# Half of the expert weights loaded and split during the tokenizer, the other half in attention

**Profile.** How to read it: one execution, slowest core, us unless ns; L and a number is a source line. 1 busy time by engine, 2 the same in 40 slices (tenths; PEclk the granted TensorE clock), 3 DMA queues, 4 the chain that set the end, 5 groups by cost and what they waited for, 6 DMA issues and landing times. The chain is left out here.

```text
span 1014.7 us, 28191 instructions
## 1 busy us (share of the span) xinstructions
PE 929.0 (92%) x9079; PEld 776.3 (77%) x9080; DVE 653.0 (64%) x1810; ACT 530.0 (52%) x1058; POOL 242.9 (24%) x291
## 2 busy tenths in 40 slices
PE   2999799999998999999998779999999999999996
PEld 2787567777776777777776678889899899889875
DVE  4222677888888888888886545555555555555543
ACT  1232578888787878788876404233233333323331
POOL 4000000022222211122222331233223223224322
PEclk9899799999999999999997879999999999999999
DMA  4122111232223222322232242223223323322310
GB/s 89 54 66 74 32 53 52 74 86 79 90 85 94 82 75 70 92 81 79 82 90 75 73 130 74 48 39 58 47 43 59 48 43 58 49 43 46 45 28 2
DMA packets 70189, 65.56 MB, mean 65 GB/s; under 512 B 19772, under 2 KB 63734, under 8 KB 70006
## 3 DMA queue, kind: packets, MB, share of 16 engines
q1 hardware_dynamic: 51286, 47.30, 17.0%
q0 software_dynamic: 18272, 16.98, 9.7%
q10 hardware_dynamic: 576, 0.56, 0.2%
HBM read 37.87 MB, written 27.73 MB: 65 GB/s over the span
## 5 line engine op out<-in xcount | busy, mean ns | idle before, releaser
L1575 ACT ACTIVATE hg<-ps,b1s 128x256 f32<-128x256 f32 (+1 forms) x312 | 115.5, 452 | 261.6 <-PE ps L1734 261.6
L1734 PE MATMUL ps<-xs,ws 128*128 128x256 bf16 (+1 forms) x1872 | 199.4, 263 | 2.6 <-issue 1.9
L1734 PEld LDWEIGHTS ps<-xs,ws 128*128 x1872 | 171.5, 98 | 26.4 <-issue 4.7
L1749 PE MATMUL ps<-ws,hs 128*128 x1680 | 189.7, 273 | 0.0
L1749 PEld LDWEIGHTS ps<-ws,hs 128*128 128x128 bf16 x1680 | 163.8, 98 | 19.3 <-issue 0.3
L821 POOL TENSOR_TENSOR rstd<-var_e,minus_half 125x2 f32<-125x2 f32 x33 | 25.6, 776 | 439.9 <-DVE var_e L931 439.8
L1691 POOL DMA_INDIRECT out<-yt,target x70 | 113.9, 1628 | 48.1 <-issue 48.1
L671 ACT ACTIVATE p<-ps 125x752 f32<-125x752 f32 x128 | 102.1, 797 | 19.3 <-PE ps L1220 17.8
L1625 DVE CAST hs<-hg 128x1024 bf16<-128x1024 f32 (+1 forms) x78 | 49.9, 640 | 83.4 <-ACT hg L1575 83.1
L687 ACT ACTIVATE qs<-ps 2x500 fp32r<-2x500 f32 x128 | 74.0, 578 | 31.9 <-PE ps L1252 30.1
L1627 DVE TENSOR_TENSOR hs<-hg,hs 128x1024 bf16<-128x1024 f32 (+1 forms) x78 | 87.1, 1116 | 2.7
(11 more groups left out here) (220 smaller groups left out, 1582.7 us busy)
## 6 DMA issues: line engine op xcount, KB each, us to landing
wraw<-in_L_ffn_w SPq DMA_DIRECT2D x128, 128.0 KB
tile_in<-rows SPq DMA_DIRECT2D x31, 272.0 KB, 3.1
h_ln<-acc SPq DMA_DIRECT2D x17, 250.0 KB
acc<-ws SPq DMA_DIRECT2D x16, 250.0 KB
h_new<-acc SPq DMA_DIRECT2D x16, 250.0 KB
out<-h_new SPq DMA_DIRECT2D x16, 250.0 KB
out<-yt,target POOLq DMA_INDIRECT x70, 4.1
tile_in<-rows SPq DMA_DIRECT2D x8, 136.0 KB, 2.1
```

Of the source, the lines that this page charges most:

```text
L1575: ins = act.activation(hg[u][:, j, 0:n * 128], hidden(j)[:, 0:n * 128], ACT.Gelu, bias=b1s[:, bass.ds(e, 1), j])
L1734: mm = pe.matmul(hidden(j)[:, 0:m * 128], w, xs[u][:, c, xp, 0:m * 128], start=n == 0, stop=n == 3 * DC - 1)
L1749: mm = pe.matmul(ps[:, BY + u, t * D:(t + 1) * D], hs[u][:, j, hp, t * 128:(t + 1) * 128], w, start=j == 0 and hp == 0 and wp == 0, stop=j ...
```

**Starting point.**

| | us |
|---|---|
| median of three runs | 1018.81 |
| lowest and highest run | 1017.4, 1021.61 |
| profiled execution, its own time | 1016.59 |
| span of its profile | 1014.7 |
| TensorE busy in the span | 929.0 |
| VectorE busy | 653.0 |
| ScalarE busy | 530.0 |

**Computes.**

```python
h = tok(x)                                   # silu(x_cat W_h + b_h) W_o + b_o + x_cat W_r + b_r
h = h + attn(layernorm(h))                   # causal, 16 heads of 16
x = layernorm(h)
probs = softmax(x @ router_w + router_b)
topv, topi = top_k(probs, 2)
gates = sum(one_hot(topi, E) * topv[..., None], axis=-2)
for e in range(E):
    y = gelu(x @ w1[e] + b1[e]) @ w2[e] + b2[e]
    out = out + gates[..., e:e + 1] * y
return h + out
```

**Patch.** 32 of the 64 parts (experts 0 to 3) are now loaded, cast and subtracted in the tokenizer, four a pass, through four buffers: three regions of `os` and `p`, which lie idle until attention, and `wraw`. The loads for the first pass stand in the block before the tokenizer; those of a later pass are issued behind the stores of the pass before it. In attention a batch takes the parts of the other half in its steps 0 and 1; its steps 2 and 3 have none. On the DMA queue of SyncE the residual's load now stands between a batch's two parts, and no longer behind the second. The tiles, the matmuls and the expert stage are as before.

```diff
@@ -437,9 +437,21 @@
 
         wraw = sb("wraw", [128, 2, D], F32)
         w_loaded, w_high, w_low = sem("w_loaded"), sem("w_high"), sem("w_low")
+        stage_rows = (os_[:, 0:NG, :].rearrange("p g n -> p (g n)"), os_[:, :, :].rearrange("p g n -> p (g n)")[:, 2 * D:4 * D],
+                      setup_part[:, 3 * BS * 2 - 2 * D:3 * BS * 2])
+        stage = [t[:, 0:2 * D].rearrange("p (w d) -> p w d", w=2) for t in stage_rows] + [wraw[:, :, :]]
+        stage_loaded = [sem(f"stage_loaded{j}") for j in range(NG)]
+        stage_high, stage_low = sem("stage_high"), sem("stage_low")
+        EARLY = E
         w1_rows = w1.rearrange("e (c p) f -> (e c) p f", p=128)
         w2_rows = w2.rearrange("e (j p) d -> (e j) p d", p=128)
         ws_parts = ws[:, :, :, :, :, :, :].rearrange("p e c w d s n -> p (e c) w d s n")
+
+        def stage_part(sp, e, j):
+            sp.dma_start(stage[j][:, 0, :], w1_rows[bass.ds(e, 1), :, j * D:(j + 1) * D]
+                         .rearrange("o p f -> (o p) f")).then_inc(stage_loaded[j], 16)
+            sp.dma_start(stage[j][:, 1, :], w2_rows[bass.ds(NG * e + j, 1), :, :]
+                         .rearrange("o p f -> (o p) f")).then_inc(stage_loaded[j], 16)
 
         def w_part(b, d, s):
             return ws_parts[:, bass.ds(b, 1), :, d, s, :].rearrange("p o w n -> p (o w) n")
@@ -476,6 +488,8 @@
                 sp.wait_ge(masks_made, 1)
                 for m in (*unit.values(), *mask["q"], *mask["k"]):
                     sp.dma_start(m[LOW:128, :, :], m[0:LOW, :, :]).then_inc(masks_copied, 16)
+                for j in range(NG):
+                    stage_part(sp, 0, j)
                 sp.wait_ge(tok["zero_out"], 16)
                 sp.wait_ge(ccol_in, 64)
                 sp.wait_ge(masks_copied, 16 * 6)
@@ -606,49 +620,62 @@
                     sp.wait_ge(x2_ready, b)
                     load_res(sp, b)
 
-                def load_part(b, d):
-
-                    if not (isinstance(b, int) and b == 0 and d == 0):
-                        sp.wait_ge(w_low, NG * b + d)
-                    sp.dma_start(wraw[:, 0, :], w1_rows[bass.ds(b, 1), :, d * D:(d + 1) * D]
+                def load_part(b, hb, odd, d):
+
+                    if isinstance(b, int) and b == 0 and d == 0:
+                        sp.wait_ge(stage_low, NG * EARLY)
+                    else:
+                        sp.wait_ge(w_low, 2 * b + d)
+                    at, col = EARLY + hb, 2 * odd + d
+                    sp.dma_start(wraw[:, 0, :], w1_rows[bass.ds(at, 1), :, col * D:(col + 1) * D]
                                  .rearrange("o p f -> (o p) f")).then_inc(w_loaded, 16)
-                    sp.dma_start(wraw[:, 1, :], w2_rows[bass.ds(NG * b + d, 1), :, :]
+                    sp.dma_start(wraw[:, 1, :], w2_rows[bass.ds(NG * at + col, 1), :, :]
                                  .rearrange("o p f -> (o p) f")).then_inc(w_loaded, 16)
 
-                def batch(b):
-
-                    load_part(b, 0)
-                    load_part(b, 1)
+                def batch(b, hb, odd):
+
+                    load_part(b, hb, odd, 0)
                     residual(b - 1)
-                    load_part(b, 2)
-                    load_part(b, 3)
+                    load_part(b, hb, odd, 1)
                     keep(b - 1)
+
+                def store_and_stage(e):
+                    for u in range(2):
+                        tokens(e, (u,))
+                        for j in (2 * u, 2 * u + 1):
+                            sp.wait_ge(stage_low, 4 * e + j + 1)
+                            stage_part(sp, e + 1, j)
 
                 tokens = tok["main_sync"](sp)
                 h_stored = tok["h_stored"]
-                tokens(0)
+                store_and_stage(0)
                 sp.wait_ge(h_stored[0], 16)
                 load_ln(sp, 0)
                 load_res(sp, 0)
                 with sp.Fori(1, 5) as e:
-                    tokens(e)
+                    store_and_stage(e)
                 sp.wait_ge(h_stored[1], 16)
                 ahead(-1)
-                for e in range(5, E):
-                    tokens(e)
+                for e in range(5, E - 1):
+                    store_and_stage(e)
+                tokens(E - 1)
                 for u in range(2):
                     sp.wait_ge(h_stored[u], 16 * E)
                 ahead(0)
-                for d in range(NG):
-                    load_part(0, d)
+                for d in range(2):
+                    load_part(0, 0, 0, d)
                 ahead(1)
-                for d in range(NG):
-                    load_part(1, d)
+                for d in range(2):
+                    load_part(1, 0, 1, d)
                 keep(0)
-                with sp.Fori(2, LAST) as b:
-                    ahead(b)
-                    batch(b)
-                batch(LAST)
+                ahead(2)
+                batch(2, 1, 0)
+                with sp.Fori(0, (LAST - 3) // 2) as k:
+                    ahead(2 * k + 3)
+                    batch(2 * k + 3, k + 1, 1)
+                    ahead(2 * k + 4)
+                    batch(2 * k + 4, k + 2, 0)
+                batch(LAST, LAST // 2, 1)
                 residual(LAST)
                 keep(LAST)
                 sp.wait_ge(pad_laid, 1)
@@ -661,10 +688,14 @@
 
             @block.scalar
             def _(act):
-                def round_w(b, d):
-                    n = NG * b + d
+                def round_w(b, hb, odd, d):
+                    n = 2 * b + d
                     act.wait_ge(w_loaded, 32 * n + 32)
-                    act.copy(w_part(b, d, 0), wraw[:, :, :]).then_inc(w_high, 1)
+                    act.copy(w_part(EARLY + hb, 2 * odd + d, 0), wraw[:, :, :]).then_inc(w_high, 1)
+
+                def round_stage(e, j):
+                    act.wait_ge(stage_loaded[j], 32 * e + 32)
+                    act.copy(w_part(e, j, 0), stage[j]).then_inc(stage_high, 1)
 
                 def exps(n, g, q):
                     act.wait_ge(st_ps, 2 * n + q + 1)
@@ -733,7 +764,14 @@
                         act.wait_ge(scattered, 64 * (b - 1))
                     normalise(h_new, 1, pay[u], x2_ready)
 
-                tokens = tok["main_scalar"](act)
+                silu = tok["main_scalar"](act)
+
+                def tokens(e, first=False, only=(0, 1)):
+                    for u in only:
+                        silu(e, first, (u,))
+                        for j in (2 * u, 2 * u + 1):
+                            round_stage(e, j)
+
                 tokens(0, True)
                 with act.Fori(1, 5) as e:
                     tokens(e)
@@ -865,10 +902,15 @@
                     dve.scalar_tensor_tensor(out=out, in0=r, scalar=factor, in1=src,
                                              op0=ALU.mult, op1=ALU.add).then_inc(done, 1)
 
-                def split_w(b, d):
-                    dve.wait_ge(w_high, NG * b + d + 1)
-                    dve.tensor_tensor(w_part(b, d, 1), wraw[:, :, :], w_part(b, d, 0),
-                                      ALU.subtract).then_inc(w_low, 1)
+                def split_w(b, hb, odd, d):
+                    dve.wait_ge(w_high, 2 * b + d + 1)
+                    dve.tensor_tensor(w_part(EARLY + hb, 2 * odd + d, 1), wraw[:, :, :],
+                                      w_part(EARLY + hb, 2 * odd + d, 0), ALU.subtract).then_inc(w_low, 1)
+
+                def split_stage(e, j):
+                    dve.wait_ge(stage_high, 4 * e + j + 1)
+                    dve.tensor_tensor(w_part(e, j, 1), stage[j], w_part(e, j, 0), ALU.subtract
+                                      ).then_inc(stage_low, 1)
 
                 def split_q(m, g):
                     dve.wait_ge(q_round, m + 1)
@@ -1009,7 +1051,14 @@
                         dve.wait_ge(scattered, 64 * b)
                     dve.tensor_copy(slot[:, :, :], slotf[:, :, :]).then_inc(slots_ready[u], 1)
 
-                tokens = tok["main_vector"](dve)
+                store_tokens = tok["main_vector"](dve)
+
+                def tokens(e, first=False):
+                    for u in range(2):
+                        store_tokens(e, first, (u,))
+                        for j in (2 * u, 2 * u + 1):
+                            split_stage(e, j)
+
                 dve.memset(ps[:, BO_, 0:S], 0.0)
                 tokens(0, True)
                 for k in range(2):
@@ -1082,19 +1131,18 @@
                             gates(b - 2, u)
                         if d == 3 and back2:
                             place(b - 2, u, before == 2)
-                        if not (last and d == 3):
-                            split_w(b, d)
+                        if d < 2:
+                            split_w(b, hb, u, d)
 
                 for b in range(5):
-                    body(b, b % 2, b, False)
+                    body(b, b % 2, b, False, b // 2)
                 with dve.Fori(0, (LAST - 5) // 2) as k:
-                    body(2 * k + 5, 1, 5, False)
```

(29 more changed lines are left out.)

**Outcome.** The kernel now needs 4.2% more time.

The changed kernel takes 1062.2 us (median of 4 runs, 1058.4 to 1064.52) against 1018.11 us of the kernel before (with a fourth run, of 1016.39 us, beside the three above): a ratio of 1.0423, 95% interval 1.0397 to 1.045. It is 4% slower. The span of its profile is 1059.1 us, 44.4 us longer.

What follows compares the result with a forecast made beforehand. The prediction took TensorE to set the pace in tokenizer and attention. From 1018.8 us, +3.5 at the start, -8 in attention and -0.5 in the last batch gave 1013.8, called 1013.5 us, range 1007 to 1021.

Steps and rivals of the forecast that it cites:

- The casts and subtractions fit beside TensorE in the tokenizer.: Tokenizer: per 8 us pass, four casts of 0.6 us and four subtractions of 0.7 us fit beside busy TensorE.
- Attention gains 8 us.: Attention: moving one of two subtractions out of the batch removes TensorE's waits for VectorE's maxima, counted as -8 us.
- TensorE's wait for VectorE's maxima: Attention: 0.6 us every batch, 7.9 us in 360 us, about 9 us over the stage; the source of the gain.
- The wait for cs: Attention: 0.6 us, on a chain TensorE, ScalarE, VectorE in a batch's first step, whose weight part stays; forecast to stay.
- It ends slower if the second part's load lands late.: Attention: load behind the residual's holds ScalarE some 0.6 us a batch; about 1023 to 1028 us; slower given 0.09.
- The start costs 3.5 us.: Before the tokenizer: eight more loads at 0.62 us take 5.0 us, 1.7 us of it elapsing anyway; counted +3.5 us.
- The last batch gains 0.5 us: Last attention batch: one cast and one subtraction fewer near its end, counted as -0.5 us.

**Why the prediction was wrong.**

**The main cause.** The kernel got slower because ScalarE, which works in order, stands at casts whose data has not landed. In attention the change put the load of a batch's second weight part behind the load of the residual on SyncE's queue; with that one order undone the kernel took 1026.5 us in place of 1062.2, and with that order alone put into the kernel before it took 1046.5 us in place of 1018.4. In the tokenizer the casts of a pass wait for loads that can start only when the pass before is subtracted, and SiLU, the tokenizer's activation, stands behind them on ScalarE, with TensorE waiting for it: casting one pass later took the tokenizer from 85.3 to 72.5 us. With both mended the kernel took 1019.9 us, not to be told from the 1018.4 of the kernel before.

**"The casts and subtractions fit beside TensorE in the tokenizer."** This step failed. It added up busy times: to about 2 us of work on either engine in a pass of 8 us came 2.4 us of casts on ScalarE and 2.8 us of subtractions on VectorE. They do fit by that count (with the casts one pass later and the old order of loads in attention the tokenizer took 70.5 us, as before). What it left out is when each load can begin and who stands behind it. One buffer for each part, filled once a pass, leaves the load only the time from the subtraction, which follows TensorE's result, to the next cast, which comes a sequence ahead of that result. In the pass with the longest wait, the subtraction ended at 47.26 us and the cast of the next parts could begin at 57.58 us: 10.3 us, more than a whole pass of 8 us. ScalarE waited 39.9 us in all at these casts, and the tokenizer took 14.9 us more: 9.4 us in which TensorE stood idle, and 5.5 us by which its matmuls, as many as before, were busy longer at a lower mean clock (0.93, not 0.96).

**"Attention gains 8 us."** This term was right in direction, and the closeness of its size is in part luck. With the residual's load put back behind both weight loads, attention (from the first to the last batch's copy of v) took 419.2 us in place of 425.8, a gain of 6.6 us. But TensorE's wait for VectorE's maxima, which was to go, fell from 8.7 to 4.9 us over these batches, and another wait of TensorE, for the exponentials in `p`, rose from 6.1 to 8.8 us. TensorE's idle time fell by 3.3 us; the other 3.3 us are as many matmuls, busy for less time at a granted clock of 1.00 in place of 0.99, which the term did not have. (The wait for cs stayed, as forecast: 8.6 us over these batches either way.) With the casts of the tokenizer one pass later as well, the gain was 4.9 us. And the changed kernel does not have the old order: its attention took 454.6 us.

**"It ends slower if the second part's load lands late."** This was the larger miss: the forecast's sum held nothing for it. The sentence had the cause, at a chance of 9 in 100 for slower, and too cheap by far: 0.6 us a batch. The runs of the changed kernel with the new order and with the old one differ by 35.4 us over 15 batches, 2.4 us a batch. Part of it was there to be read: the cast stands in the same step as the normalisation that releases the residual's load, and in a batch of the kernel before it began 5.4 us after that normalisation ended (410.45 and 405.10 us). With the new order the load has 250 KB ahead of it on the same queue, and GpSimd's scatter of the routed rows beside it. In one batch of the changed kernel the 128 KB transfers were issued by 440.18 us and the cast began at 446.33 us; with the residual behind them they were there within 4.6 us. The Trainium skill, page "DMA: Bandwidth & Descriptors", section "Queues, rings and completion order", says that each DMA engine takes a queue's descriptors in ring order and changes between queues packet by packet. The trace fits the first: behind the residual's 250 KB the load landed later. The scatter ran beside the load with either order, and no run here shows what it adds; nor is it shown why three of the twelve batches between 200 and 580 us waited for less than 0.8 us.

The late load cost more than its wait. Between the two orders, TensorE's idle time in attention differs by 20.0 us (47.9 and 27.9) and the busy time of as many matmuls by 15.4 us (406.7 and 391.3). After eight of the nine waits of 2.0 to 2.4 us TensorE was granted half its clock; in one such batch the output projection took 3.35 us where it takes 1.99 at the full clock. Over 200 to 540 us the mean granted clock was 0.95, and 1.00 again once the order was undone; so the lower clock follows from the late load and is not a cause of its own. The two levels are those of the Trainium skill, page "TensorE: Matmul & The Clock Gate", section "What's actually happening" (1.2 and 2.4 GHz); the trace has both, 0.50 and 1.00.

**"The start costs 3.5 us."** Right in mechanism, 2.7 us in size: the eight issues took 0.49 us each in place of the 0.62 us of the mask copies. (5.0 less 1.7 is 3.3 and not 3.5, a slip that changes nothing.) **"The last batch gains 0.5 us"**: that batch and the routing took 3.1 us less; no run here shows why.

**What is left when both are mended.** In the two traces, 2.7 us at the start and 3.1 us between the tokenizer and attention stand against 4.9 us gained in attention and 2.6 us behind it. The medians, 1019.9 and 1018.4 us, give a ratio of 1.0012 (0.999 to 1.0034): no difference. The work that moved was mostly off the path, and what little it gave is paid back about where the first loads and the last casts stand.

**What to carry to other kernels.**

Before moving work to an engine that has idle time, follow each of its waits once around: which instruction frees the buffer, when the load can be issued, when it lands, when it is asked for, and what stands behind the asker in its queue. A new wait on an in-order engine delays all that is queued behind it, however idle that engine is on the mean. And the order of transfers on one DMA queue is part of the kernel: here the same transfers in another order were worth 28 us in the kernel before and 36 us in the changed one, so those that somebody will soon stand still for go first.

**What the runs showed of the hardware.**

The time of a load from its issue to its landing is no constant: for the transfers of 128 KB into `wraw` in the changed kernel it was 2.5 us at the least, 3.0 in the median and 6.3 at the most. With the residual's load put back behind them in attention it was 2.6, 3.4 and 6.3 us, so that order alone does not make the longest. Nor is the time of an issue: SyncE took 0.36 us in the median for a load into `wraw` in attention, and 1.42 us at the most; in the tokenizer it took 1.8 and 2.5 us for a load and a store, while the DMA engines moved 132 GB/s on the mean.

TensorE's granted clock fell from 1.00 to 0.50 after eight of the nine waits of 2.0 to 2.4 us between 200 and 580 us of the changed kernel, for 3 to 7 us each time. It stayed at 1.00 after the ninth, of 2.2 us, and after the waits for the maxima of up to 0.8 us; in the kernel before, whose waits in 180 to 540 us were 0.7 us at the most, it was 1.00 throughout 200 to 540 us.
